# Convolutions of all batches moved into the front, expert regions with gated rows, and attention of all batches as one pipeline with the softmax product on GpSimd

## The chip, the cores and the metric

One core of a Trainium2 chip runs the whole kernel in one launch. The metric is the device time of one launch in microseconds; lower is better. The kernel before takes 1000.91 us, the median of 3 runs (998.48 to 1002.52).

## What is computed

Four batches of 512 tokens with 512 channels are normalised per token. Two results are added to the input: an attention behind a convolution, and a mixture of eight experts of which each token uses two. Cut to what matters:

```python
xn = layernorm(x)                                    # (4, 512, 512)
qkv = conv1d(xn, conv_w, taps=3) + conv_b            # 3 x 128 channels: q, k, v
qh, kh, vh = q @ wq + bq, k @ wk + bk, v @ wv + bv   # 16 heads of 64, blocks of 128 tokens
s = where(causal, (qh / 8) @ kh.T, -1e9)             # per head and block 128 x 128
o = softmax(s) @ vh
attn = (o @ wo + bo) @ proj_w + proj_b
w = top-2 of softmax(xn @ gate_w.T), made to sum to 1
ffn = sum over the two experts e of w[e] * ((silu(xn @ w1[e].T) * (xn @ w3[e].T)) @ w2[e].T)
return x + attn + ffn
```

## The kernel before

All large products are made of three fp32r matmuls (`three_passes`, L83): the operands are split into a rounded part ("hi", ACT or POOL) and the rest ("lo", DVE or POOL), and hi\*hi, hi\*lo and lo\*hi are added in PSUM. One such group with 512 columns is called a triple below. Transposes and the small products of the attention are plain fp32.

The kernel is three blocks, each ended by all engines together, and each engine's order is written out by hand.

- `front` (from L643): loads x (L700), normalises tile by tile on DVE (`norm`, from L885; its last instruction is L910), transposes tiles on PE and sends them through the router (L792, one 8-row product for each 128x128 part). It then computes the convolution of batch 0 (`pe_conv`, 36 triples in three units of 12), the routing on DVE (L931 to L1012), and the whole attention of batch 0, between whose steps PE computes the convolution of batch 1 (`pe_fill`). The weights of the convolution and the projections are split by ACT (L291) and POOL (L300). When the routing is known, POOL scatters rows to the expert regions in DRAM: 15 indirect DMAs of zeros (L754) and 32 of rows (L758). The result of batch 0 goes to DRAM (`base`, L1023).
- `experts_block` (from L1026): 39 tiles of 128 rows in a loop. PE does `up` (48 matmuls), `transpose_act`, `transpose_rows` of the next rows and `down` of the tile before (19 matmuls, the last is L1203). ACT copies the result (`store_y`, L1263) and stores it. POOL splits the next expert's weights while PE works. The first expert is split by ACT and DVE at the start of the block (L1078, L1085). At the end POOL splits again the convolution's and the projections' weights (L1156) for the last block.
- `back` (from L1354): batches 1 to 3, one after the other. For each: 24 projection triples (`pe_proj`), then 8 steps of attention (`pe_steps`). A step is one block of 128 tokens and 8 heads. In the first two batches the rows of the next batch are read again, transposed and convolved between the steps. POOL gathers for each tile of tokens the two expert rows, multiplies them with the gates (L1435) and adds them (L1432 to L1440).

One step of attention: PE computes scores (L459), DVE masks them (L547) and takes the negative maximum (L552), ACT takes the exponentials with their sums (L512), DVE inverts the sums (L559) and multiplies the 128x1024 exponentials by them (`scale`, L561), PE transposes (L471), DVE copies the transposed part out of PSUM (L574), PE multiplies with the values (L496), and ACT copies that (L522). Three buffers `s` go round (`RINGS`). From a batch's sixth step on PE also does the products with `wo` (L618); the output product (L625) stands at the end of the batch, and DVE adds the rest (L1522).

Of the kernel before, what the change touches and what calls it, by code (L numbers as in the profile page):

```python
# [12 lines left out]
P = 128  # L29
# [14 lines left out]
LEAST_TILES = TOPK * TOK // P  # L44
SPARE = EXPERT_TILES - LEAST_TILES
SLOTS = EXPERT_TILES * P
NPAD = NE + SPARE
DUMP = SLOTS

# [6 lines left out]


# [4 lines left out]
RAWW = max(c for c, _ in PIECES)  # L62
TAPS, PROJ = 3, 3
NO = W * PROJ
HP = H // 2
GH = 8
GP = GH // 2
STEPS = TPB * H // GH
LP = LEN + 2
RINGS = 3  # L70
LATE = STEPS - TPB + 1
OUT_BANKS = (1, 2, 5, 7)
FILL_BANKS = (7, 7, 3)
TAKE = (1, LATE, STEPS - 1)
NP = 2 * HP + 2 * TPB
NV = 2 * TPB
COLUMNS = PROJ + 2 * HP + 1
WSPLITS = TAPS + PROJ

FILL = [(0, 6), (0, 6), (1, 6), (1, 4), (1, 2), (2, 6), (2, 4), (2, 2)]  # L80

# [24 lines left out]

def build(nc, x, conv_w, columns, wq, wk, wv, bv, wo, proj_w, proj_b, gate, experts, out):
    xn_d = nc.dram_tensor("xn_rows", [TOK, DM], F32, kind="Internal").ap()
    xg_d = nc.dram_tensor("dispatched_rows", [SLOTS + NPAD * P, DM], F32, kind="Internal").ap()
    y_d = nc.dram_tensor("expert_rows", [SLOTS, DM], F32, kind="Internal").ap()  # L110
    base_d = nc.dram_tensor("first_attention", [LEN, DM], F32, kind="Internal").ap()
    ctx = ExitStack()
    with ctx:
        def keep(name, shape, dt=F32):
            return ctx.enter_context(nc.sbuf_tensor(name, shape, dt))


        t = dict(
            ident=keep("ident", [P, P]),
            slot=keep("slot", [P, TOPK, NT], I32),  # L120
            gates=keep("gates", [P, TOPK, NT]),
            tile_waits=keep("tile_waits", [1, EXPERT_TILES], I32),
            tile_slots=keep("tile_slots", [1, EXPERT_TILES], I32),
            released=keep("released", [1, NE + 1], I32),


            qkvh=keep("second_qkvh", [P, PROJ, LEN], F32R),
            qkvl=keep("second_qkvl", [P, PROJ, LEN], F32R),

            columns=keep("columns_s", [P, COLUMNS]),  # L130
            bvb=keep("bvb", [P, H * DH]),
            shared_at=aligned(nc.sbuf_base),

            shared=keep("shared", [P, 2, RAWW]),
        )


        t["first_raw"] = nc.alloc_sbuf_tensor_at("first_raw", [P, PIECE_AT[FIRST]], F32, offset=nc.sbuf_base)

        t["cw_at"] = aligned(nc.sbuf_base) + 4 * (2 * HP * LEN + HP * W + 2 * DM)  # L140
        t["pw_at"] = t["cw_at"] + 4 * (2 * TAPS * DC * NO + 2 * DC * LP + TPB * H * DH + HP * LEN)
        t["cw"] = nc.alloc_sbuf_tensor_at("last_cw", [P, 2, TAPS * DC, NO], F32R, offset=t["cw_at"])
        t["pw"] = nc.alloc_sbuf_tensor_at("last_pw", [P, PROJ, 2, H * DH], F32R, offset=t["pw_at"])
        for slot, at, size in ((1, t["cw_at"], 2 * TAPS * DC * NO), (3, t["pw_at"], 2 * PROJ * H * DH)):
            assert nc.sbuf_base + 4 * slot * WCOLS <= at and at + 4 * size <= nc.sbuf_base + 4 * (slot + 1) * WCOLS

        t["base_stored"] = [ctx.enter_context(nc.semaphore(f"base_stored{i}")) for i in range(2)]
        t["y_stored"] = ctx.enter_context(nc.semaphore("y_stored"))
        t["first_loaded"] = ctx.enter_context(nc.semaphore("first_loaded"))
        banks = [ctx.enter_context(nc.psum_tensor(f"bank{i}", [P, 512], F32)) for i in range(8)]  # L150
        weights = (conv_w, columns, wq, wk, wv, bv, wo, proj_w, proj_b)
        front(nc, t, banks, x, gate, weights, experts, xn_d, xg_d, base_d)
        experts_block(nc, t, banks, experts, (conv_w, wq, wk, wv), xg_d, y_d)
        back(nc, t, banks, x, weights, xn_d, y_d, base_d, out)


class Attention:

    def __init__(self, nc, ctx, t, banks, weights, name, first):
        def sb(what, shape, dt=F32):
            return ctx.enter_context(nc.sbuf_tensor(name + what, shape, dt))

        def sem(what):  # L170
            return ctx.enter_context(nc.semaphore(name + what))

        self.nc, self.banks, self.ident, self.weights = nc, banks, t["ident"], weights

        qk_at = aligned(nc.sbuf_base)
        self.qk = sb("qk", [P, 2, HP, LEN])
        self.wo_s, self.pj_s = sb("wo_s", [P, HP, W]), sb("pj_s", [P, DM])
        self.pjb_at = aligned(nc.sbuf_base)
        self.pjb = sb("pjb", [P, DM])
        cw_at = aligned(nc.sbuf_base)  # L180
        cw = sb("cw", [P, 2, TAPS * DC, NO], F32R)
        self.xTh, self.xTl = sb("xTh", [P, DC, LP], F32R), sb("xTl", [P, DC, LP], F32R)
        if not first:
            self.vh, self.oT = sb("vh", [P, TPB, H * DH]), sb("oT", [P, HP, LEN])
# [1380 lines left out]
```

## Time and profile before

| | us |
|---|---|
| three runs | 1002.52, 1000.91, 998.48 |
| median | 1000.91 |
| span of the profiled execution, first to last instruction | 994.9 |
| median minus that span | 6.0 |

The profiled execution's own time is not told apart from the three runs; its span is 994.9 us, and 3.6 to 7.6 us lie around it if it is one of them. The page gives 93% of the span to PE, 49% to POOL, 42% to DVE and 33% to ACT. In the line of 40 slices PE stands at nine tenths or more nearly everywhere, with its low slices at the very start, at the seventh and eighth slice (between the front and the experts) and at the last six. A busy PE is not PE at its peak: matmuls overlap, so the time between two starts is its pace, and the sums below use that.

### The profile page before, as it was taken

To read this page: it belongs to the slowest core of one execution; us is meant where nothing else is said; L and a number is where in the kernel's file an instruction comes from. 1 tells how busy PE (TensorE), PEld (TensorE's weight loads), DVE (VectorE), ACT (ScalarE), POOL (GpSimd) and SP (SyncE) were. 2 spreads that over 40 slices of the span, in tenths; PEclk is the share of its full clock that TensorE was granted. 3 is DMA by queue.
4 is the path that set the end of the run, shared out by engine and by line. 5 is a ranking of instruction groups with operands and counts; after the bars stand their busy time and mean duration, and the time that the engine had idled before them with its cause. 6 is when DMAs were issued, how large, how long until landed. Compare 5 with 4: busy or idle time off the path is not lost. (4 is left out here: it accounts for less than half of the span.)

```text
span 994.9 us, 17826 instructions
## 1 busy us (share of the span) xinstructions
PE 924.4 (93%) x5592; PEld 805.9 (81%) x5593; DVE 414.2 (42%) x740; ACT 326.9 (33%) x905; POOL 488.0 (49%) x347
## 2 busy tenths in 40 slices
PE   3699997899999999999999999999979899899877
PEld 2477775899999999999999999999967687677655
DVE  6835883512221222122222212221216864983793
ACT  4315662422221222122212222221215544552483
POOL 3505760570921912909309275450005775776675
PEclk9899999899999999999999999999999999999999
DMA  9303547351531521534314344231005025112311
GB/s 340 107 19 138 202 182 273 125 177 32 170 107 42 171 95 45 179 95 152 125 38 168 103 139 138 67 102 42 22 32 170 22 65 190 42 42 95 117 44 64
DMA packets 41824, 111.35 MB, mean 112 GB/s; under 512 B 4864, under 2 KB 9984, under 8 KB 41792
## 3 DMA queue, kind: packets, MB, share of 16 engines
q1 hardware_dynamic: 22128, 64.52, 19.1%
q0 software_dynamic: 7280, 23.86, 7.1%
q10 hardware_dynamic: 12384, 22.55, 6.9%
q8 instruction: 19, 0.31, 0.1%
q14 instruction: 13, 0.11, 0.0%
HBM read 81.03 MB, written 29.88 MB: 111 GB/s over the span
## 5 line engine op out<-in xcount | busy, mean ns | idle before, releaser
L86 PE MATMUL bank<-whi,xTh 128*128 x624 | 218.8, 351 | 3.5 <-DVE xTl L1319 3.5
L88 PE MATMUL bank<-whi,xTl 128*128 x624 | 215.5, 345 | 0.0
L87 PE MATMUL bank<-wlo,xTh 128*128 x624 | 215.0, 345 | 0.0
L1078 POOL CAST whi<-shared 128x1536 fp32r<-128x1536 f32 (+2 forms) x49 | 67.5, 1378 | 237.3 <-PE bank L1203 197.0
L1314 DVE TENSOR_TENSOR act<-silu,bank 128x384 f32<-128x384 f32 x78 | 43.0, 551 | 301.8 <-PE bank L1190 301.7
L1085 POOL TENSOR_TENSOR wlo<-shared,whi 128x1536 fp32r<-128x1536 f32 (+1 forms) x42 | 150.9, 3593 | 3.4
L1256 ACT ACTIVATE silu<-bank 128x384 f32<-128x384 f32 x78 | 39.4, 505 | 275.1 <-PE bank L88 275.1
L86 PEld LDWEIGHTS bank<-whi,xTh 128*128 128x128 f32 x624 | 118.2, 189 | 6.3 <-issue 4.2
L87 PEld LDWEIGHTS bank<-wlo,xTh 128*128 128x128 f32 x624 | 118.3, 190 | 2.5
L88 PEld LDWEIGHTS bank<-whi,xTl 128*128 128x128 f32 x624 | 117.8, 189 | 0.6
L86 PE MATMUL bank<-whi,aTh 128*128 x234 | 95.4, 408 | 3.0 <-DVE aTh L1329 3.0
L88 PE MATMUL bank<-whi,aTl 128*128 x234 | 92.5, 395 | 0.0
L87 PE MATMUL bank<-wlo,aTh 128*128 x234 | 92.3, 394 | 0.0
L512 ACT ACTIVATE b_s<-b_s,b_nmax 128x128 f32<-128x128 f32 x192 | 74.3, 389 | 25.2 <-DVE b_nmax L552 25.1
L1263 ACT ACTIVATE ysb<-bank 128x512 f32<-128x512 f32 x39 | 23.3, 598 | 155.1 <-PE bank L1203 155.1
L1435 POOL TENSOR_SCALAR ye<-ye,gate 128x512 f32<-128x512 f32 x32 | 52.1, 1634 | 25.4 <-DMA ye<-expert_rows,idx 25.4
L1311 DVE TENSOR_TENSOR act<-silu,bank 128x128 f32<-128x128 f32 x39 | 11.3, 289 | 108.1 <-ACT silu L1256 108.1
L86 PEld LDWEIGHTS bank<-whi,aTh 128*128 128x128 f32 x234 | 44.0, 188 | 11.8 <-issue 3.2
L88 PEld LDWEIGHTS bank<-whi,aTl 128*128 128x128 f32 x234 | 43.9, 188 | 10.3
L87 PEld LDWEIGHTS bank<-wlo,aTh 128*128 128x128 f32 x234 | 44.1, 188 | 9.0
L1426 POOL DMA_INDIRECT ye<-expert_rows,idx x32 | 35.3, 1102 | 18.1 <-POOL gate L1423 13.2
L305 POOL MEMSET b_mask<- 128x128 f32 x1 | 0.2, 204 | 83.9 <-POOLq L1030 83.9
(245 smaller groups left out, 1728.8 us busy)
## 6 DMA issues: line engine op xcount, KB each, us to landing
shared<-in_experts SPq DMA_DIRECT2D x28, 768.0 KB, 4.3
shared<-in_experts SPq DMA_DIRECT2D x14, 832.0 KB, 4.4
xrow<-dispatched_rows ACTq DMA_DIRECT2D x39, 256.0 KB, 2.7
expert_rows<-ysb ACTq DMA_DIRECT2D x39, 256.0 KB, 2.0
xb<-in_x SPq DMA_DIRECT2D x4, 1024.0 KB, 8.2
first_raw<-in_experts SPq DMA_DIRECT2D x4, 768.0 KB, 8.7
res<-in_x SPq DMA_DIRECT2D x12, 256.0 KB, 3.8
out<-res SPq DMA_DIRECT2D x12, 256.0 KB, 2.3
```

The source lines that it names most:

```text
L86: nc.tensor.matmul(out, hi, rhi, start=first, stop=False)
L87: nc.tensor.matmul(out, hi, rlo, start=False, stop=False)
L88: return nc.tensor.matmul(out, lo, rhi, start=False, stop=last)
L512: last = self.nc.scalar.activation(self.s[:, g % RINGS, j, :], self.s[:, g % RINGS, j, :], ACT.Exp, bias=self.nmax[:, g % RINGS, j:j + 1], ...
L1078: return eng.activation(dst, src, ACT.Copy) if eng is nc.scalar else eng.tensor_copy(dst, src)
L1085: return eng.tensor_tensor((wlo if i < NPC - 1 else whi)[rows, at], source(i, half, rows), whi[rows, at].bitcast(F32), ALU.subtract)
L1256: s.activation(silu[:, f0:f0 + f], (hA1, hB1)[part][:, 0:f], ACT.Silu).then_inc((siluA, siluB)[part], 1)
L1263: s.activation(ysb[:], yP[:], ACT.Copy).then_inc(y_copied, 1)
L1311: v.tensor_tensor(act[:, FF - FLAST:].rearrange("p (r c) -> p r c", c=FLAST), silu[:, FF - FLAST:FF].unsqueeze(1).to_broadcast(four), hB3[ ...
L1314: v.tensor_tensor(act[:, f0:f0 + f], silu[:, f0:f0 + f], (hA3, hB3)[part][:, 0:f], ALU.mult)\
L1426: g.indirect_dma_start(ye[:, k, :], None, y_d[:, :], bass.IndirectOffsetOnAxis(ap=idx[:, k:k + 1].bitcast(U32), axis=0))\
L1435: g.tensor_scalar(ye[:, k, :], ye[:, k, :], gate[:, k:k + 1], None, ALU.mult).then_inc(scaled, 1)
```

## The change

- The front computes the convolutions of all four batches, in 12 units of 12 triples, each cut in three parts between which transposes and router products stand. The transposed rows serve both the convolution and the router; the router's weights are two rows of 8 in one 128x128 operand (`g128`), used with 512 columns. No attention is left in the front. The split results go to DRAM (`qkv_d`), those of batch 0 stay in SBUF. ACT and DVE split the convolution's weights; POOL splits nothing there.
- Rows for experts have 513 entries: the gate stands in the last one. Each expert has a fixed region of 2176 rows, so rows can be sent as soon as the ranks are known. Zero rows go out by eight plain DMAs of SP instead of 15 indirect ones. A tile's first row is read from a table (`tile_rows`) by ACT.
- In the expert block DVE writes `y * gate + proj_b / 2` in one instruction instead of ACT's copy. So POOL's multiplications by gates and its addition of the bias fall away later. The convolution's weights are not split again.
- The last block is one pipeline of 32 half-head steps (a step: 8 heads of one block of 128 tokens) with 96 projection triples: 20 before the loop, then three in each step. POOL does `scale` for each step, one gather and one addition.

```diff
-NPAD = NE + SPARE
-DUMP = SLOTS
-
+REGION = TOK + P
+DUMP = NE * REGION
+ROW = DM + 1
+STEPS = HALVES * TPB
+S_BANKS, PT_BANKS, PV_BANK, FILL_BANKS, OUT_BANK = (0, 1), (4, 5), 6, (2, 3), 7
+EARLY = 8
```

PE's order in the front:

```diff
+            for i in range(TPB):
+                transpose_x(i)
+            for p in range(UNITS * PARTS):
+                if p == 3:
+                    router(0)
+                if p == 4:
+                    transpose_x(4)
+                    transpose_x(5)
...
+                if p == 13:
+                    transpose_logits(3)
+                if p == 17:
+                    ranks()
+                conv(p)
```

DVE's order in the front, up to the third part of the weights:

```diff
+            norm(0)
+            norm(1)
+            for i in range(TPB):
+                lo_x(i)
+            lo_cw(0)
...
+            norm(2)
+            lo_cw(1)
+            lo_conv(0)
+            lo_x(4)
+            lo_x(5)
+            norm(3)
+            lo_x(6)
+            lo_x(7)
+            lo_cw(2)
```

POOL's scatter in the front:

```diff
+            pool.wait_ge(routed, 1)
+            for k in range(TOPK):
+                if k:
+                    pool.wait_ge(sent, 16 * NT * k)
+                g.tensor_copy(xb[:, :, DM], gates[:, k, :]).then_inc(gate_placed, 1)
+                pool.wait_ge(gate_placed, k + 1)
+                for i in range(NT):
+                    g.indirect_dma_start(xg_d[:, :],
+                                         bass.IndirectOffsetOnAxis(ap=slot[:, k, i:i + 1].bitcast(U32), axis=0),
+                                         xb[:, i, :], None).then_inc(sent, 16)
```

DVE's result of a tile in the expert block:

```diff
+            def biased_y(n):
+                d.wait_ge(y_done, n)
+                d.wait_ge(gate_kept, n)
+                if not isinstance(n, int) or n > 1:
+                    d.wait_ge(y_stored, (n - 1) * 16)
+                v.scalar_tensor_tensor(ysb[:], yP[:], t["tile_gates"][:, bass.ds(n - 1, 1)], t["half_pjb"][:],
+                                       ALU.mult, ALU.add).then_inc(y_copied, 1)
```

The last block: the product on POOL, and the loops of POOL, PE and DVE:

```diff
+            def scale(st):
+                pool.wait_ge(inv_ready, st + 1)
+                g.tensor_tensor(s[:, st % RINGS], s[:, st % RINGS],
+                                rinv[:, st % 2, :].unsqueeze(2).to_broadcast([P, GH, P]), ALU.mult).then_inc(p_scaled, 1)
...
+            for st in range(STEPS):
+                n, k = st // 2, st % 2
+                if st + 1 < STEPS:
+                    scale(st + 1)
+                if n + 1 < NT:
+                    gather(n + 1, k)
+                add(n, k)
+                if st in (3, 11):
+                    load_qkv(2 + st // TPB // 2)
...
+            for g in range(STEPS):
+                wo, outs = at_step(g)
+                if g + 3 < STEPS:
+                    scores(g + 3)
+                if outs is not None:
+                    widen(outs)
+                if triple_at(g, 0) is not None:
+                    project(triple_at(g, 0))
+                values(g)
+                if triple_at(g, 1) is not None:
+                    project(triple_at(g, 1))
+                if wo is not None:
+                    mix(wo)
+                if g + 1 < STEPS:
+                    transpose_p(g + 1)
+                if triple_at(g, 2) is not None:
+                    project(triple_at(g, 2))
...
+            for g in range(STEPS):
+                outs = at_step(g)[1]
+                pT_copy(g)
+                if g + 1 < STEPS:
+                    inverse(g + 1)
+                if g:
+                    kv_copy(triple_at(g - 1, 2))
+                if g + 3 < STEPS:
+                    mask_scores(g + 3)
+                kv_copy(triple_at(g, 0))
+                if g + 3 < STEPS:
+                    max_scores(g + 3)
+                if outs is not None:
+                    finish(outs)
+                kv_copy(triple_at(g, 1))
```

`mix` is the product with `wo`, `widen` the one with `proj_w`. For the first 12 tiles of tokens `mix` comes in steps 5, 7, 9 and so on and `widen` in the step behind it; those of the last four come in steps 29 to 31 and after the loop. `project` waits until the copy of the triple two before it has freed its bank.

## Rows read from the trace of the kernel before

**Rows 1.** Windows by stage: stretch, length, busy us (instructions) of each engine, PE clock, DMA.

```profile
0.00:55.30 55.30, 30.36 (x208) 20.99 (x209) 38.27 (x81) 21.64 (x35) 20.86 (x28) 0.94 0.58 210
55.30:169.30 114.00, 108.97 (x704) 86.52 (x703) 67.83 (x145) 49.44 (x166) 49.53 (x47) 0.99 0.42 161
169.30:743.50 574.20, 563.70 (x3042) 523.81 (x3042) 136.77 (x280) 130.95 (x241) 250.03 (x110) 0.99 0.32 104
743.50:994.90 251.40, 221.40 (x1641) 174.55 (x1640) 171.29 (x234) 124.85 (x463) 167.54 (x162) 0.98 0.27 85
```

**Rows 2.** Timeline, a router tile (start, length, form, count); window with 72 convolution matmuls.

```profile
48.09 1.04 PE L792 MATMUL bank<-rT,gTf 128*8 128x128 f32 x8
...
55.30:72.10 16.80, 16.80 (x74) 13.71 (x74) 7.54 (x30) 2.28 (x3) 0.00 (x0) 1.00 0.00 1
```

**Rows 3.** Timeline, DVE in the front: norm of a group, and one under POOL's work.

```profile
6.40 2.47 DVE L892 BATCH_NORM_STATS2 stats<-xb 128x6 f32<-128x512 f32 x4 [6.40 <-DMA xb<-in_x]
13.11 1.91 DVE L910 TENSOR_SCALAR xb<-xb,mv,rstd 128x512 f32<-128x512 f32 x4
19.55 8.14 DVE L910 TENSOR_SCALAR xb<-xb,mv,rstd 128x512 f32<-128x512 f32 x4
```

**Rows 4.** Timeline, DVE routing: its first operation and the last before the ranks.

```profile
55.45 0.29 DVE L931 TENSOR_REDUCE col<-bank 128x16 f32<-128x128 f32 x1 [8.12 <-PE bank L800]
67.71 0.22 DVE L961 TENSOR_TENSOR upto<-before 128x64 f32<-128x64 f32 x1
```

**Rows 5.** Groups by line and form, the scatter of rows: busy, mean ns, idle before.

```profile
L758 POOL DMA_INDIRECT dispatched_rows<-xb,slot x32 | 34.9, 1091 | 9.8 <-issue 9.8
```

**Rows 6.** Timeline, the slowest scatter, and PE's turn from experts to the last block.

```profile
141.81 2.00 POOL L758 DMA_INDIRECT dispatched_rows<-xb,slot  x1 [0.31 <-issue]
...
743.11 0.40 PE L1203 MATMUL bank<-whi,aTh 96*128 x1
745.97 0.47 PE L86 MATMUL bank<-second_qkvh,last_pw 128*128 128x512 f32 x1 [2.46 <-POOL b_xTl L313]
```

**Rows 7.** Timeline, PE: a product with wo, and one step with convolution between.

```profile
146.61 1.95 PE L618 MATMUL bank<-f_oT,f_wo_s 128*128 128x128 f32 x16
...
871.34 1.09 PE L496 MATMUL bank<-b_pT,b_vh 128*64 128x128 f32 x16 [0.55 <-DVE b_pT L574]
...
873.22 0.48 PE L86 MATMUL bank<-b_xTh,last_cw 128*128 128x512 f32 x1
...
875.46 1.16 PE L459 MATMUL bank<-b_qk 64*128 64x128 f32 x16
...
879.66 1.09 PE L496 MATMUL bank<-b_pT,b_vh 128*64 128x128 f32 x16 [0.15 <-DVE b_pT L574]
```

**Rows 8.** Groups by line and form, DVE, from 743.5 us on.

```profile
L552 DVE TENSOR_REDUCE b_nmax<-b_s 128x8 f32<-128x1024 f32 x24 | 29.3, 1220 | 0.8
L574 DVE COPY b_pT<-bank 128x512 f32<-128x512 f32 x40 | 25.9, 680 | 11.5 <-PE bank L471 11.5
```

**Rows 9.** Groups, POOL: a two-input operation of 1024 columns, and the gathers.

```profile
L300 POOL TENSOR_TENSOR f_pw<-f_pwf,f_pw 128x1024 fp32r<-128x1024 f32 x3 | 7.2, 2409 | 2.0 <-ACT f_pw L291 2.0
...
L1426 POOL DMA_INDIRECT ye<-expert_rows,idx x32 | 35.3, 1102 | 18.1 <-POOL gate L1423 13.2 <-issue 4.6 <-DMA alsob<-first_attention 0.3
```

**Rows 10.** One line's durations in ns (least/median/most): DVE's product, POOL's addition.

```profile
L561 DVE TENSOR_TENSOR b_s<-b_s,b_rinv x24: 1224/1238/2476, 771.0 to 974.2; 128x1024 f32<-128x1024 f32 x24
L1440 POOL TENSOR_TENSOR res<-res,ye x12: 1265/1282/2147, 763.9 to 986.2; 128x512 f32<-128x512 f32 x12
```

**Rows 11.** Timeline, DVE's product while POOL adds.

```profile
951.54 2.48 DVE L561 TENSOR_TENSOR b_s<-b_s,b_rinv 128x1024 f32<-128x1024 f32 x1
...
951.65 1.27 POOL L1432 TENSOR_TENSOR res<-res,b_pjb 128x512 f32<-128x512 f32 x1
```

**Rows 12.** Timeline, the end: PE's last product with values, DVE's last addition.

```profile
981.78 1.09 PE L496 MATMUL bank<-b_pT,b_vh 128*64 128x128 f32 x16
...
991.78 0.69 DVE L1522 TENSOR_TENSOR res<-bank,res 128x512 f32<-128x512 f32 x1 [2.68 <-PE bank L625]
```

More of the change, by code:

```diff
@@ L643, in front @@
-def front(nc, t, banks, x, gate, weights, experts, xn_d, xg_d, base_d):
+        base = aligned(nc.sbuf_base)
+        t["base"] = base
+        t["first_raw"] = nc.alloc_sbuf_tensor_at("first_raw", [P, PIECE_AT[FIRST]], F32, offset=base)
+        quarter = [base + 4 * WCOLS * i for i in range(5)]
+        t["quarter"] = quarter
+        hi_quarter, lo_quarter = Placed(nc, quarter[1], quarter[2]), Placed(nc, quarter[3], quarter[4])
+        t["pw"] = hi_quarter("pw", [P, PROJ, 2, H * DH], F32R)
@@ new lines, in _ @@
+            hi_x(7)
+            hi_cw(2)
+            hi_conv(1)
+            copy_lT(1)
+            hi_x(8)
+            hi_x(9)
+            deviations(4)
+            hi_x(10)
+            hi_x(11)
+            hi_conv(2)
+            copy_lT(2)
+            for i in range(12, 16):
+                hi_x(i)
+            hi_conv(3)
+            copy_lT(3)
+            a.wait_ge(shifted, 1)
+            s.activation(prob[:], work[:], ACT.Exp).then_inc(exp_done, 1)
+            for u in range(4, UNITS):
+                hi_conv(u)
@@ L1347, in _ @@
             tile(0, before=False)
-            with d.Fori(1, EXPERT_TILES - 1) as n:
+            tile(1)
+            with d.Fori(2, EXPERT_TILES - 1) as n:
                 tile(n)
@@ L1408, in _ @@
+            for i in range(TPB):
+                sp.wait_ge(out_stored[i], 16 * (NT // TPB))
         @block.gpsimd
@@ new lines, in scores @@
+            def scores(st):
+                half, k = st // TPB, st % TPB
+                if k == 0:
+                    pe.wait_ge(q_ready, (half + 1) * GP)
+                    pe.wait_ge(k_ready, (half + 1) * GP)
+                if st >= 1:
+                    pe.wait_ge(masked, st)
+                tok = slice(k * P, (k + 1) * P)
+                for pr in range(GP):
+                    for par in range(2):
+                        rows = slice(DH * par, DH * (par + 1))
+                        last = nc.tensor.matmul(banks[S_BANKS[par]][:, pr * P:(pr + 1) * P], qk[rows, half % 2, 0, pr, tok],
+                                                qk[rows, half % 2, 1, pr, tok], start=True, stop=True)
+                last.then_inc(s_done, 1)
```

1396 lines of the change are left out of this document (594 added, 802 removed).

## The prediction

> **What bounds the kernel now.** I read the line of forty slices first, then windows cut at the turns between the blocks [rows 1]. The experts, 169.3 to 743.5 us, have PE busy for 563.7 of 574.2 us and every other engine under half: that stretch is PE's and the change leaves its products alone. The time to be won lies in the other three windows, 55.3, 114.0 and 251.4 us long, together 420.7 us. In the first PE is busy for 30.4 us and DVE for 38.3 us. There the timeline of DVE shows why: four normalisations of 512 columns take 1.91 us, and 8.14 us where POOL splits weights at the same time [rows 3]. No convolution runs until 55.3 us. In the last window PE is busy for 221.4 of 251.4 us, but busy overstates PE: its pace says what the work is worth. A convolution matmul costs 16.80/72 = 0.233 us [rows 2], a triple 0.70. Among small products nine cost 875.46 - 873.22 = 2.24 us, so a triple 0.75; values and transposes of a step cost 873.22 - 871.34 = 1.88, scores 1.16 [rows 7].
>
> **Front.** The first load is half as large as the one that lands at 6.40 us [rows 3]; I take 4.5. From load to normalised rows a group of four needs 13.11 + 1.91 - 6.40 = 8.6 us with another group's statistics (about 2.5) inside, 6.1 alone; a group of two about 4.1. Two such groups: 12.7 us. Four hi/lo copies through two banks add 3.5, the first third of the convolution's weights (1536 columns, hi on ACT, then lo on DVE; DVE's two-input operation is 1.22 us for 1024 [rows 10], so 1.8, and I take 1.5 for ACT) the rest: the convolution starts at 19 us in place of 55.3. From there it is PE's sum. 432 matmuls by 0.233: 100.7. The router: 32 matmuls of 512 columns, 7.5 (before: 16 tiles by 1.04 [rows 2] = 16.6). Transposes of the other 12 tiles, 4 each by 1.03/8 (eight span 1.03 at most [rows 7]): 6.2. Small transposes and ranks: 2. A start at the lower clock: 2 (the first window's clock is 0.94 [rows 1]). One stall: the third part of the weights stands on DVE behind two copies, the norm of group 3 (about 6.5 us) and two more copies, and comes about 4 us after PE has finished unit 2. Sum: 19 + 100.7 + 7.5 + 6.2 + 2 + 2 + 4 = 141.4; with the last copies and the turn of the block, 144. What must hide beneath: routing. The last logits are there near 78 us; the chain from the first operation to the ranks took 12.5 us [rows 4] and four parts of 2.8 us stand on PE before `ranks`, so the row numbers come at 93. The scatter took 34.9 + 9.8 = 44.7 us for 32 [rows 5]; with one wait for landing between the gates (3 us) it ends at about 141. It is hidden with 3 us to spare: a slower scatter shows one to one. The 15 indirect DMAs of zeros are off POOL; eight plain ones stand on SP, which has nothing else then. SP's stores of q, k, v pass behind the loads of the first expert; they are only needed by POOL's first split, 15 us into the next block. Gain of the front: 169.3 - 144 = 25.
>
> **Experts.** Same 39 tiles, same matmuls, 574.2/39 = 14.7 us each. ACT gives up the copy and takes one column's copy, a register load and a wait; DVE takes the copy. DVE's new wait for `y_done` stands ahead of the next tile's product, which needs PE's following 24 matmuls first (over 4 us), and its own busy share here is 136.8/574.2 [rows 1]; ACT's wait for the gate holds only the load of rows that are used a tile later. I book 0; if the cover were gone the copy of about 0.7 us would cost 39 x 0.7 = 27. The convolution's three splits fall away at the end, under PE's cover. Experts end at 718. The turn was 745.97 - 743.51 = 2.5 us and waited for POOL's constants [rows 6]; without them 1.5.
>
> **Last block.** Before the loop: 20 triples, three scores, one transpose. Two banks serve the triples, so two triples need one triple and a copy of 0.7 to 0.75, about 0.78 each: 15.6 + 3.4 + 1.0 + 1 for the first heads' copies = 21. In the loop PE needs per step 2.24 + 1.88 + 1.16 = 5.3, and from step 5 half of a `mix` (1.95 with its tail [rows 7]; 1.75 as pace, an estimate) and of a `widen` (0.9, my estimate: 512 fp32 columns as two passes of a triple's matmul, about 0.47 each), so 6.7. DVE needs two transposed parts, two masked parts and two copies by 0.68, the maximum 1.22 [rows 8], the inverse and half an addition, 6 x 0.68 + 1.22 + 0.2 + 0.35 = 5.85. ACT was the least busy of the four here (124.9 of 251.4 us for 24 steps [rows 1], 5.2 a step with everything) and stays behind them. POOL's product is not in this trace. The nearest row is its two-input operation of the same 1024 columns, 2.41 us [rows 9]; below, a gain over it is excluded, since the same form has the same number of elements and twice the least addition of 512 gives 2.53 [rows 10]; so 2.4; above, the slowest addition took 2.147/1.265 = 1.7 times the least [rows 10], so 4.1. I take 2.41, the same form. A step of POOL is then 2.41 + 0.83 (13.2/16, the wait ahead of a gather) + 1.10 + 1.28 + 0.2 = 5.8 [rows 9, 10]. It is below PE's 6.7. The ring behind it is as long: transposes 1.03, copies 1.36, inverse 0.2, product 2.41, four handovers 0.4 = 5.4. So steps 0 to 4 go by DVE, 5 x 5.8 = 29; steps 5 to 24 by PE, 20 x 6.7 = 134; steps 25 to 31 have no triples left and go by POOL, 7 x 5.8 = 41. The end: before, from the last values to DVE's last addition, 991.78 + 0.69 - 981.78 = 10.7, plus 2.4 to the span's end [rows 12, 1]; now one `mix` less stands there, 10.5 in all. Stalls between engines in fixed order: the step of 8.32 us held 0.56 + 0.15 of idle PE [rows 7]; with shorter turns I book 0.2 a step, 6.4. Sum: 21 + 29 + 134 + 41 + 10.5 + 6.4 = 242. What the three starts and ends of batches cost before goes into one, and so 251 us for three batches' attention and two convolutions become 242 for four batches' attention.
>
> A row bears on the product's neighbours: DVE's product took 2.48 us where POOL's addition of 1.27 ran inside it [rows 11], 1.22 + 1.27, as if it stood still meanwhile. The Trainium skill (SBUF — State Buffer, "Who interferes with whom") states that a DVE instruction with two SBUF inputs and a GpSimd instruction that reads SBUF exclude each other, while one with at most one SBUF input goes free. This trace agrees. The new loop gives DVE no operation with two SBUF inputs (masks, copies and additions read PSUM), so by the rule POOL's product keeps its 2.41.
>
> **The time.** 144 + 574 + 1.5 + 242 = 962 us of span. The median stands 6.0 over the span before; 968.
>
> **Rivals.** (1) *POOL's product takes the bound, slower.* No row has an operand repeated along a row on POOL. If the repeated factor doubles the product to 4.8, POOL's step is 8.2 and the ring 7.8; 32 x 8.2 + 21 + 10.5 = 294, time 1020. It decides from 32 steps of (1006 - 968 + 210)/32 = 7.75 us, a product of 4.4 on. Against it: the rows above end at 4.1. At 4.1 the time is 998. Chance 0.11. (2) *The product's surcharge goes onto the path in full.* DVE's product has 1.24 in the middle [rows 10], POOL's 2.41: if each step is longer by the difference, 32 x 1.17 = 37, time 1005, no change. For it: product, transposes and copies form a ring; against it: PE's 6.7 is longer than that ring. The Trainium skill (GPSIMD Engine Reference, "Engine selection") says that GpSimd is about two times slower at two-input elementwise work and recommends VectorE. By that rule this part of the change is a loss; the trace's ratio agrees. Chance 0.06. (3) *The scatter sets the front's end.* Single ones took 2.00 us [rows 6]; at that price 32 x 2.3 + 96 + 2 = 172 in place of 144, time 996. Chance 0.04. (4) *Coupling.* Stalls as large per step as in the step of 8.32 (0.7 to 0.8): 18 us more, 986. For it: four engines within 1.5 us of each other in one fixed order. Chance 0.14. (5) *The front starts later,* as loads or norms come late and the convolution begins at 30: 979. Chance 0.07. (6) Forecast: 0.58, its own range 952 to 984.
>
> A measurement of this kernel tells about 0.5% from no change. Faster: 0.58 + 0.14 + 0.07 = 0.79. Same: (2) and (3), 0.10. Slower: 0.11. The range must leave out (1) and half of (2); the low end is the sum without stalls and cold start (968 - 12) and 6 for what I may have counted twice: 950 to 996.
>
> **What would show it.** Right: the convolution's first matmul near 19 us; DVE's normalisations at 0.5 us each; experts' windows of the same length; POOL's product near 2.4 us; PE's step 6.7 us between `values` in the middle and 5.8 at the end. Wrong: a product over 4 us with PE waiting for it, the last scatter after PE's last convolution, experts' tiles longer than 14.7 us in the mean.

## The result: the gain is 5 us, not 33

The kernel after takes 994.48 us, the median of six runs (991.71 to 995.66), beside 999.69 us for the kernel before in the same comparison. The ratio is 0.9944, with an interval of 0.9925 to 0.9963. The forecast was 968.0. The profiled execution of the kernel after took 994.07 us and has a span of 992.1 us.

Windows of the kernel after, cut behind the last convolution of the front, where ACT takes up the first expert's weights (2.8 us ahead of PE's first transposes) and at the end of the experts (columns as in [rows 1]):

```profile
0.00:143.50 143.50, 123.38 (x550) 99.85 (x551) 65.07 (x195) 26.86 (x45) 24.09 (x46) 0.99 0.51 143
143.50:181.00 37.50, 0.00 (x0) 0.00 (x0) 0.53 (x1) 0.00 (x0) 10.89 (x12) 0.53 0.82 200
181.00:757.00 576.00, 565.46 (x3042) 525.80 (x3042) 165.97 (x319) 111.79 (x242) 236.21 (x105) 0.99 0.32 105
757.00:992.00 235.00, 222.49 (x1856) 170.25 (x1856) 170.86 (x273) 144.88 (x593) 135.15 (x98) 0.99 0.27 83
```

The second line is the whole story. For 37.5 us PE and ACT do nothing and DVE next to nothing; POOL runs twelve instructions, the last of the scatter among them, and the DMA engines are busy for 0.82 of the time. The forty slices of the page show the same hole at the seventh digit:

```profile
PE   3899970499999999999999999999997899999997
...
PEclk9999995699999999999999999999999999999999
DMA  7003999253251351441512515261101032422222
```

The timeline of the kernel after, PE, at that hole, and ACT's load that ends it (start, length, operation, idle time before it and its cause):

```profile
178.41 2.55 ACTq L864 DMA_DIRECT2D xrow<-dispatched_rows  x1
...
183.80 1.12 PE L789 MATMUL bank<-ident,xrow 128*128 128x128 f32 x4 [41.28 <-DMA xrow<-dispatched_rows]
```

PE has finished the front at 183.80 - 41.28 = 142.5 us and waits 41.3 us for the first tile of expert rows. Before, the same wait was there too, but 5.44 us long: the experts' window began at 169.3 us [rows 1] and the first transposes of rows at 173.28. ACT loads the tile at 178.41, in the first moments of the next block, and that block can't begin before the last scatter has landed. The scatter's own timeline on POOL:

```profile
91.77 0.21 POOL L296 COPY xb<-gates 128x16 f32<-128x16 f32 x1 [87.86 <-DVE padrowi L607]
...
111.76 0.97 POOL L299 DMA_INDIRECT dispatched_rows<-xb,slot  x1 [0.30 <-issue]
137.15 0.21 POOL L296 COPY xb<-gates 128x16 f32<-128x16 f32 x1 [24.41 <-DMA dispatched_rows<-xb,slot]
...
156.77 0.97 POOL L299 DMA_INDIRECT dispatched_rows<-xb,slot  x1 [0.30 <-issue]
```

The issues are quick, 0.97 us and 0.30 us of gap for each; those of [rows 5] took 1.09 in the mean. It is the landing that is late: 24.41 us after the sixteenth issue POOL may write the second gates, and the thirty-second, issued at 156.77, lands 16.9 us later, at 173.7. The next block begins 3.5 us behind that landing, and ACT's load stands 1.2 us behind its start. From issue to landing one of these DMAs took 4.7, 16.2 and 25.3 us (least, median, most; landings are told apart by the order of issue).

### The profile page after: what moved, and what is told of

The parts are those of the page before. It is cut to its first block and busy times, and to the rows that moved or that the text cites. A ratio compares the mean times of both kernels' runs of the same rounds, so it can differ in the third digit from the quotient of the medians.

```text
span 992.1 us, 17360 instructions
## 1 busy us (share of the span) xinstructions
PE 911.3 (92%) x5448; PEld 795.9 (80%) x5449; DVE 402.4 (41%) x786; ACT 283.5 (29%) x880; POOL 406.3 (41%) x260
## 5 line engine op out<-in xcount | busy, mean ns | idle before, releaser
L1220 ACT ACTIVATE s<-s,nmax 128x128 f32<-128x128 f32 x256 | 98.9, 391 | 4.1 <-DVE nmax L1287 4.1
L1074 POOL TENSOR_TENSOR s<-s,rinv 128x1024 f32<-128x1024 f32 x32 | 60.7, 1897 | 80.2 <-DVE rinv L1291 80.2
L961 DVE SCALAR_TENSOR_TENSOR ysb<-bank,tile_gates,half_pjb 128x512 f32<-128x512 f32 x39 | 29.3, 751 | 126.7 <-PE bank L824 126.7
L1059 POOL DMA_INDIRECT ye<-expert_rows,y_slot x32 | 31.8, 994 | 105.4 <-DMA expert_rows<-ysb 100.7
L65 PE MATMUL bank<-xT,cw 128*128 128x512 f32 x144 | 58.8, 408 | 7.8 <-DVE cw L513 7.8
L789 PE MATMUL bank<-ident,xrow 128*128 128x128 f32 x156 | 23.9, 277 | 41.3 <-DMA xrow<-dispatched_rows 41.3
L67 PE MATMUL bank<-xT,cw 128*128 128x512 f32 x144 | 58.2, 404 | 0.0
L66 PE MATMUL bank<-xT,cw 128*128 128x512 f32 x144 | 58.1, 403 | 0.0
L1296 DVE COPY pT<-bank 128x512 f32<-128x512 f32 x64 | 41.2, 685 | 36.0 <-PE bank L1137 35.2
## 6 DMA issues: line engine op xcount, KB each, us to landing
qkv_parts<-staged SPq DMA_DIRECT2D x9, 512.0 KB, 24.4
```

Of the source, the lines that this page charges most:

```text
L65: nc.tensor.matmul(out, hi, rhi, start=first, stop=False)
L66: nc.tensor.matmul(out, hi, rlo, start=False, stop=False)
L67: return nc.tensor.matmul(out, lo, rhi, start=False, stop=last)
L1059: g.indirect_dma_start(ye[:, n % 2, k, :], None, y_d[:, :], bass.IndirectOffsetOnAxis(ap=y_slot[:, k, n:n + 1].bitcast(U32), axis=0))\
L1074: g.tensor_tensor(s[:, st % RINGS], s[:, st % RINGS], rinv[:, st % 2, :].unsqueeze(2).to_broadcast([P, GH, P]), ALU.mult).then_inc(p_scale ...
L1220: last = sc.activation(s[:, st % RINGS, j, :], s[:, st % RINGS, j, :], ACT.Exp, bias=nmax[:, st % RINGS, j:j + 1], accum_out=rsum[:, st % ...
```

## Experiments: the hole

Three causes could be told apart: the size of a row (513 entries, 2052 bytes); the volume, since the zeros, the expert weights, the stores of q, k, v and the rows now go out in the same 50 us; and the wait between the two choices, which holds back the second sixteen. The kernels of this part and the next were measured in four groups, and in these the kernel before took 999.69, 1000.19, 999.09 and 1000.33 us; so times of different groups can be set beside each other to about 1 us.

**Rows of 512 entries.** The gate overwrites channel 511, so the experts compute with one wrong channel; the shape of all work stays.

```diff
-ROW = DM + 1
+ROW = DM
+GATE = DM - 1
...
-                g.tensor_copy(xb[:, :, DM], gates[:, k, :])...
+                g.tensor_copy(xb[:, :, GATE], gates[:, k, :])...
...
-  s.activation(..., xrow[:, DM:ROW], ACT.Copy)
+  s.activation(..., xrow[:, GATE:GATE + 1], ACT.Copy)
```

> The rows sent to the experts and the zero rows have 512 entries (2048 bytes) in place of 513; the gate overwrites the last channel, so one channel of each row and with it the output is not the reference's. Everything else, its order too, is the changed kernel. Theory A (rows of 2052 bytes make the DMA engines slow, whatever else they carry): the scatter's first half lands near 115 us instead of 137, the hole in PE's work between the front and the experts (143 to 181 us) shrinks from 39 to under 12 us, time 962 to 970. Theory B (too much is asked of the DMA engines in one stretch: 4.7 MB of expert weights, 2.1 MB of zeros, 8.4 MB of rows, 3.1 MB of q, k, v): the bytes change by 0.2%, so the hole stays over 30 us, time 990 to 996. Theory C (the wait between the two scatters, for the gate's column): same as B.

Measured: 964.62 us. The hole shrank from 41.3 to 13.4 us.

**Rows of 528 entries**, 2112 bytes, the sixteen behind the channels being the gate and 15 zeros.

```diff
-ROW = DM + 1
+ROW = DM + 16
...
+            g.memset(xb[:, :, DM:ROW], 0.0).then_inc(tails, 1)
...
-  s.activation(..., xrow[:, DM:ROW], ACT.Copy)
+  s.activation(..., xrow[:, DM:DM + 1], ACT.Copy)
```

> Rows have 528 entries (2112 bytes, a multiple of 64), the gate stands in entry 512 as before and 15 entries are zeros. Computes all of it. If theory A is right and what counts is where a row starts and ends: hole under 14 us, time 963 to 972, faster than both kernels. If what counts is that a row is longer than 2048 bytes: hole as in the changed kernel, time 990 to 996. Theories B and C: 992 to 998, since 3% more bytes are sent.

Measured: 968.62 us (968.07 to 969.39, four runs), ratio 0.9692 with an interval of 0.9667 to 0.9717. Rows that are 60 bytes *longer* save 26 us. In this kernel's timeline POOL waits 9.87 us between the choices, and PE 14.26 us for the first tile:

```profile
124.44 0.21 POOL L299 COPY xb<-gates 128x16 f32<-128x16 f32 x1 [9.87 <-DMA dispatched_rows<-xb,slot]
...
158.26 1.12 PE L792 MATMUL bank<-ident,xrow 128*128 128x128 f32 x4 [14.26 <-DMA xrow<-dispatched_rows]
```

The windows from 94 to 118 and from 118 to 144 us show what the DMA engines did (the last two columns are their busy share and GB/s), first for the kernel after:

```profile
94.00:118.00 24.00, 24.00 (x105) 19.43 (x104) 8.32 (x38) 1.80 (x3) 14.47 (x15) 1.00 1.00 296
118.00:144.00 26.00, 24.52 (x106) 19.64 (x105) 2.98 (x4) 2.32 (x4) 5.07 (x6) 1.00 1.09 205
```

and for rows of 528:

```profile
94.00:118.00 24.00, 24.00 (x105) 19.46 (x104) 9.33 (x40) 1.99 (x3) 15.78 (x16) 1.00 0.93 359
118.00:144.00 26.00, 26.00 (x113) 20.84 (x111) 2.25 (x3) 2.06 (x3) 14.79 (x16) 1.00 0.97 373
```

A share above 1 shows that the times of packets overlap in this count; it means no more than full. In both kernels the engines are full all the time. With rows of 2052 bytes they move 205 GB/s in the second stretch, with rows of 2112 bytes 373. So a busy share of 1.0 says nothing of how much is moved; share and GB/s have to be read together. The queues show that it isn't the scatter alone. These are the DMA queues from 94 to 144 us (packets, MB, share of 16 engines), after and then rows of 528:

```profile
q1 hardware_dynamic: 2348, 8.19, 71.5%
q0 software_dynamic: 1280, 4.20, 32.8%
```

```profile
q1 hardware_dynamic: 2880, 10.16, 53.5%
q0 software_dynamic: 2400, 8.11, 41.3%
```

Of the 16 engines over 50 us, a megabyte of the scatter's queue took 0.328 x 800 / 4.20 = 62 us of one engine's time, and 41 with rows of 528. A megabyte of the other queue took 70 and 42. That queue carries the zeros, which have the row's size too, but also expert weights and stores, which don't. The loads of weights in it landed after 18.5 us in place of 12.7. The trace's single packets say the same of the stores: from 118 to 144 us a packet of 4096 bytes of q, k, v took 384 ns in the mean, and 162 with rows of 528. The landings are medians of the same window, after and then rows of 528:

```profile
first_raw<-in_experts SPq DMA_DIRECT2D x4, 768.0 KB, 18.5
```

```profile
first_raw<-in_experts SPq DMA_DIRECT2D x4, 768.0 KB, 12.7
```

**Without the wait.** The gate column is written once, so the second choice carries the gates of the first, and the second sixteen follow at once. Rows are of 513 entries.

```diff
-                if k:
-                    pool.wait_ge(sent, 16 * NT * k)
-                g.tensor_copy(...); pool.wait_ge(gate_placed, k + 1)
+                if k == 0:
+                    g.tensor_copy(...); pool.wait_ge(gate_placed, k + 1)
```

> The gate's column is written once and both scatters go out without the wait between them, so the second expert's rows carry the first one's gate. Theory C (the wait of 24 us between the halves of the scatter is what makes the hole): the last rows are issued near 133 us and the experts start some 20 to 24 us earlier, time 970 to 974. Theories A and B: the DMA engines are busy all the time from 94 to 170 us and the bytes stay, so the rows land less than 6 us earlier, time 986 to 994.

Measured: 994.77 us; PE's wait is 39.92 us. The wait of 24.4 us between the choices was worth nothing, because the DMA engines had work throughout it (share 1.01 from 94 to 144 us, 243 GB/s): rows sent earlier only stand longer in the queue.

**Less volume.** Six of the stores of q, k, v are left out (3.1 MB of the 19.0 MB that go between 94 and 172 us, 244 GB/s for 78 us), and the last block loads the second batch's q, k, v for the others.

```diff
-            for u in range(2 * PROJ, UNITS):
-                store_qkv(u)
...
-                g.dma_start(t["qkv"][b % 2][:], qkv_d[b]...)
+                g.dma_start(t["qkv"][b % 2][:], qkv_d[1]...)
```

> The six stores of q, k, v of batches 2 and 3 (3.1 MB) are left out and the last block loads those of batch 1 in their place. Theory B (volume): 3.1 of 18.3 MB less in the stretch from 94 to 172 us, so it ends 13 us earlier and the time is 978 to 983. Theory A: the stores have rows of 4096 bytes and are not what is slow; less than 8 us, time 984 to 992. Theory C: 992 to 994.

Measured: 989.10 us, PE's wait 38.05 us. A sixth of the volume brings 5 us against 26 to 30 for the row's size. The expectation of theory B, 978 to 983, isn't met: the last scatter lands 4.0 us earlier (169.7 us for 173.7) and not 13. To leave out the zeros, 2.1 MB, wasn't tried, as the experts read them.

**Which side.** In SBUF the rows stand 2112 bytes apart, the zero rows too, and only 2052 of each are sent, to DRAM rows of 2052.

```diff
-        xb = rest("xb", [P, NT, ROW])
+        xb = rest("xb", [P, NT, DM + 16])
-                                         xb[:, i, :], None)
+                                         xb[:, i, 0:ROW], None)
```

> Against the changed kernel only the source in SBUF is changed: its rows stand 2112 bytes apart, 2052 of them are sent, and the rows in DRAM stay 2052 bytes apart. Computes all of it. Theory A1 (what is slow is the DRAM side: rows that start and end at odd places there): as the changed kernel, hole 36 to 41 us, time 990 to 996. Theory A2 (the SBUF side, rows that start at odd places in a partition): as with 528 entries, 965 to 971.

Measured: 997.85 us, PE's wait 42.59 us, landings 3.9, 16.8 and 24.3 us. Aligning the rows in SBUF changes nothing. The cause lies in what is sent or in where it lands in DRAM. The two weren't separated: 2052 bytes sent to DRAM rows of 2112 wasn't tried.

**How much is enough.** The edit of rows of 528, with `DM + 8`, `DM + 4` and `DM + 2`:

```diff
-ROW = DM + 16
+ROW = DM + 8        # then DM + 4, DM + 2
```

> Rows of 520 entries (2080 bytes, a multiple of 32 and not of 64) in SBUF and DRAM, gate in entry 512, seven zeros behind. Computes all of it. If 32 bytes are enough: 965 to 971 as with 2112 bytes. If 64 bytes are what counts: 985 to 996.

> Rows of 516 entries (2064 bytes, a multiple of 16 and not of 32) in DRAM and SBUF, gate in entry 512, three zeros behind. Computes all of it. If a multiple of 16 bytes is enough: 964 to 970, as 2080 bytes gave. If DRAM rows must start and end at 32 bytes: 985 to 998, a hole of over 30 us before the experts.

> Rows of 514 entries (2056 bytes, a multiple of 8 and not of 16), gate in entry 512, one zero behind. Computes all of it. If 8 bytes are enough and only rows at odd multiples of 4 bytes are slow: 964 to 971. If rows must keep to 16 bytes: 985 to 998, the first scatter lands in 15 us or more.

| entries | bytes | time | PE's wait | scatter to landing, least/median/most |
|---|---|---|---|---|
| 513 (after) | 2052 | 994.48 | 41.28 | 4.7 / 16.2 / 25.3 |
| 514 | 2056 | 970.94 | 17.06 | 2.8 / 6.6 / 13.0 |
| 516 | 2064 | 968.85 | 15.06 | 2.7 / 6.2 / 11.6 |
| 520 | 2080 | 966.63 | 14.13 | 2.7 / 6.7 / 11.6 |
| 528 | 2112 | 968.62 | 14.26 | 2.7 / 6.8 / 11.5 |
| 512 | 2048 | 964.62 | 13.39 | 2.7 / 5.9 / 11.7 |

(513 and 528 are medians of six and four runs, the others single runs, so that of the last five rows only 514's may stand apart, by its wait.) The step lies between 2052 and 2056 bytes, and no large power of two is needed: 2056 is a multiple of 8 bytes and of nothing larger, and the median landing of its scatters is within a microsecond of that of 2048. But 2052 is the only slow size that was tried. All fast ones are multiples of eight bytes; that every size off them is slow is not shown.

The Trainium skill (DMA: Bandwidth & Descriptors, "How a descriptor splits into AXI transactions") splits a transfer at boundaries of 256 bytes and lets one that starts off such a boundary pay for the bytes before its start. By that rule, as an estimate, rows of 2056, 2064 and 2080 bytes would cost about what rows of 2052 do, since nearly all of them (all but one in 32, 16 and 8) start off the boundary as well. The measurements differ: those three land after 6.2 to 6.7 us and 2052 after 16.2. Why 2052 bytes, an odd number of four-byte words, are dear is open here.

**What is left of the hole.** From rows of 528, the gate column is written in two halves with a semaphore each, so that each half of the second choice waits only for the same half of the first, issued eight DMAs earlier.

```diff
+                    h = i // (NT // 2)
+                    if i % (NT // 2) == 0:
+                        if k:
+                            pool.wait_ge(sent[h], 16 * NT // 2)
+                        g.tensor_copy(xb[:, part, DM], gates[:, k, part])...
```

> From the kernel with rows of 528 entries: the gate's column is written in two halves of eight tiles, and the second scatter of the first eight tiles waits for these alone, not for all 16. Computes all of it. With fast rows the wait of 9.9 us between the scatters is what puts the last row behind PE's last convolution (144.7 us); without it the last row is issued near 134 us and the front ends with PE. Expected: experts' first load 4 to 6 us earlier, time 962 to 965. If it is the volume in the engines that now sets the end (7.3 us from the last issue to the next block), less than 2 us: 966 to 969.

> The kernel with the scatter in two halves, with rows of 2080 bytes in place of 2112. Computes all of it. 1.5% fewer bytes in the full engines: 961 to 965, the same as with 2112 within what can be told apart.

Measured, with 528 entries: 965.05 us (961.46 to 966.65, four runs), ratio 0.9651 (0.9624 to 0.9678), and with 520 entries 965.93 us, ratio 0.9655 (0.9620 to 0.9691). In the trace of the first, of an execution of 961.46 us, POOL no longer waits between the choices:

```profile
102.63 0.20 POOL L303 COPY xb<-gates 128x8 f32<-128x8 f32 x1
113.01 0.21 POOL L303 COPY xb<-gates 128x8 f32<-128x8 f32 x1
123.43 0.20 POOL L303 COPY xb<-gates 128x8 f32<-128x8 f32 x1
...
153.71 1.11 PE L796 MATMUL bank<-ident,xrow 128*128 128x128 f32 x4 [11.44 <-DMA xrow<-dispatched_rows]
```

The last issue moves from 144.08 to 132.85 us, 11 us earlier, and PE's wait falls by 3 us only. The DMA engines have a share of 0.98 and move 377 GB/s from 94 to 144 us, so what was issued earlier waited there: the last scatter lands 10.4 us after its issue, at 143.3 us; with rows of 528 and the one wait it was 2.8 us and 146.9. ACT's first load starts 3.6 us earlier, where 4 to 6 were expected.

That is 1.0 us after PE has done its last convolution, so nearly all of the 11.4 us that are left stand behind the scatter: 4.4 us until ACT issues its load in the next block, and 6.1 from there to PE's transposes. With the one wait the 14.3 us are 2.9, 4.3 and 7.0. The load itself has become longer. These are ACT's first loads of a tile in the kernel before, with rows of 528, and with rows of 528 in two halves:

```profile
169.33 0.41 ACTq L1239 DMA_DIRECT2D xrow<-dispatched_rows  x1
```

```profile
151.23 4.58 ACTq L867 DMA_DIRECT2D xrow<-dispatched_rows  x1
```

```profile
147.65 3.65 ACTq L871 DMA_DIRECT2D xrow<-dispatched_rows  x1
```

In every changed kernel this first issue takes 2.5 to 4.6 us, and each later one on ACT's queue 0.3 to 0.4, as all of them did before. In the new order ACT first reads the tile's row from the table, so its load stands 1.2 us behind SP's loads for the next expert, with which it went out at once before (169.33 and 169.34 us). Whether that is the cause wasn't tried.

With 3.5% under the kernel before, the two kernels with halves (965.05 and 965.93 us, not to be told apart) are the fastest of the study that keep the gate in a column of its own.

## Experiments: the softmax product on POOL

The hole hides whether the change's second half pays, so both kernels here start from rows of 528 and are held against its 968.62 us (span 966.2).

**The product back on DVE**, behind the inverse.

```diff
-            def scale(st):            # on POOL
-                pool.wait_ge(inv_ready, st + 1)
-                g.tensor_tensor(s[...], s[...], rinv[...].to_broadcast([P, GH, P]), ALU.mult)
+                d.wait_ge(inv_ready, st + 1)      # on DVE, behind the inverse
+                v.tensor_tensor(s[...], s[...], rinv[...].to_broadcast([P, GH, P]), ALU.mult)
```

> From the kernel with rows of 528 entries: the softmax product goes back to DVE, behind the inverse of its step, and POOL keeps gathers and additions. Computes all of it. Theory D (DVE is the tightest engine of the loop beside PE): DVE's step is 5.85 + 1.24 = 7.1 and more where POOL's additions stop it, above PE's 6.77, so 12 to 30 us slower than 968.6: 980 to 998. Rival (the chain through the product counts, not the engine's sum: DVE's product is 0.7 us shorter than POOL's): 963 to 970.

**The product twice on POOL**, so the result is divided by the sum twice.

```diff
+                g.tensor_tensor(s[...], s[...], rinv[...], ALU.mult).then_inc(twice, 1)
+                pool.wait_ge(twice, st + 1)
                 g.tensor_tensor(s[...], s[...], rinv[...], ALU.mult).then_inc(p_scaled, 1)
```

> From the kernel with rows of 528 entries: POOL does the softmax product twice, one after the other, so its output is not the reference's and its price 3.8 us in place of 1.9. It measures the rival of the prediction (POOL's product takes the bound). By the ring (transposes 1.03, copies 1.36, inverse 0.2, product 3.8, handovers 0.6: 7.0) the step goes from 6.8 to 7.0 or 7.3 in the middle and by 1.9 in the last seven: 982 to 998. If the product had been hidden in full, in the last seven steps too: 966 to 972. If it were on the path in full: 32 x 1.9 = 61, 1029.

Measured: 980.32 us with DVE's product, 984.66 us with two on POOL, each a single run and each near the low end of its first range. The groups by line, rows of 528 and then the product on DVE:

```profile
L1077 POOL TENSOR_TENSOR s<-s,rinv 128x1024 f32<-128x1024 f32 x32 | 60.7, 1897 | 80.2 <-DVE rinv L1294 80.2
L1299 DVE COPY pT<-bank 128x512 f32<-128x512 f32 x64 | 41.2, 685 | 36.0 <-PE bank L1140 35.3
```

```profile
L1288 DVE TENSOR_TENSOR s<-s,rinv 128x1024 f32<-128x1024 f32 x32 | 41.4, 1293 | 1.1
L1294 DVE COPY pT<-bank 128x512 f32<-128x512 f32 x64 | 41.0, 681 | 16.0 <-PE bank L1132 16.0
```

An engine that takes 60.7 us for a job wins over one that takes 41.4, because POOL had 80.2 us of idle time ahead of it and DVE has hardly any: from 731 to 940 us DVE is busy for 188.15 us with the product and for 161.67 without it. The move to POOL is worth 11.7 us (the product on DVE is a single run); in the traces the last block takes 234.2 us with it and 248.0 without. The Trainium skill (GPSIMD Engine Reference, "Engine selection") calls GpSimd about two times slower at two-input elementwise work and recommends VectorE. Here the ratio is 1.90/1.29 = 1.5, and the advice doesn't hold in this loop, since it weighs the two durations and not who has time.

Doubling POOL's product adds 61 us of work and 16 us of time. The twenty middle steps, which hold half a `mix` and half a `widen` each besides their triples, absorb it almost wholly: 137.9 us for 136.0. The first five, without these, take 34.9 us for 27.6, and the six steps behind the triples 39.4 for 30.6: there PE waits for POOL, as once here,

```profile
941.69 1.97 PE L1144 MATMUL bank<-ident,s 128*128 128x128 f32 x8 [2.27 <-POOL s L1081]
```

and a step takes 6 to 7 us in place of 5. By rival (1)'s formula a product of 3.8 us gives POOL a step of 7.2 us and the last block 32 x 7.2 + 21 + 10.5 = 262 us; it took 982.9 - 730.7 = 252.2, for 234.2 with one product. Its mechanism is there, cheaper than it was priced, and from somewhere between 1.9 and 3.8 us on.

## Why the prediction was wrong, step by step

The same four terms, from the positions in PE's timeline. The forecast's 144 us for the front are 141.4 to PE's last convolution and 2.6 for the last copies and the turn of the block. Its 574 us for the experts begin ahead of the load of the first rows, as [rows 1] do, and that load took 173.28 - 169.3 = 4.0 us. Both are put to the wait here.

| term | forecast | after | rows of 528 |
|---|---|---|---|
| front, until PE has done its last convolution | 141.4 | 142.5 | 144.0 |
| wait for the first expert rows | 6.6 | 41.3 | 14.3 |
| experts and turn | 571.7 | 574.1 | 573.7 |
| last block | 242 | 234.2 | 234.2 |
| span | 962 | 992.1 | 966.2 |
| around the span | 6.0 | 2.0 | 2.2 |

Before, PE's wait was the 5.44 us in front of the line at 173.28. The last row of the table was mis-sized too: in each run for which time and span are both on record, of the kernel before as well, the time is 1.5 to 2.2 us over the span. The 6.0 set the median against the span of an execution that was quicker than it.

**Front, until PE is done: right.** The forecast let the convolution start at 19 us and stand about 4 us for the third part of the weights. Both are in the timeline of the kernel after (PE, idle time and its cause in brackets):

```profile
19.14 0.76 PE L65 MATMUL bank<-xT,cw 128*128 128x512 f32 x1 [3.90 <-DVE cw L513]
...
45.91 0.50 PE L65 MATMUL bank<-xT,cw 128*128 128x512 f32 x1 [3.88 <-DVE cw L513]
```

A normalisation takes 0.5 us (two in 1.00 us), the value expected once POOL splits no weights beside it [rows 3]; the row numbers are there at 91.8 us for 93. Rival (5), a late start, didn't occur.

**"with one wait for landing between the gates (3 us) it ends at about 141": this step failed.** It priced the scatter by what stands on POOL, 32 issues and their gaps [rows 5], and that part held: 32 issues of 1.27 us are 40.7, for 44.7. It priced the landing between the gates with a constant of 3 us, and the landing of the last row at nothing, since it counted the scatter as hidden when its last issue had ended. Measured were 24.41 us between the gates and 16.9 us from the last issue to its landing. The step took no account of what the DMA engines had to carry meanwhile. In the window that held the old scatter they had a share of 0.42 [rows 1]. The change puts eight plain DMAs of zeros, six loads of expert weights, six stores and 32 scatters next to each other, all of which I had placed on queues and none on the engines. The forecast named each queue the work moved to ("SP has nothing else then") and stopped there.

The rows of before would have warned of it. The first window moves 210 GB/s at a share of 0.58 [rows 1], so an estimate of 362 GB/s at a full one, and the change brings 18.5 MB into the stretch behind 94 us: 4.9 of weights, 2.1 of zeros, 8.4 of rows and 3.1 of q, k, v. That is 51 us of full engines where 50 were left, with nothing to spare.

With rows of 528 the wait is 14.3 us, 7.7 more than the forecast's 6.6, and no single cause makes it:

- 2.9 us until the last scatter has landed, 146.9 us for PE's 144.0. The wait between the gates was 9.87 us for 3, while the quicker issues gave 4 back. That full engines make this wait is argued from their share (0.95, 366 GB/s from 94 to 144 us) and not shown on its own. At the end nothing queued any more: the last scatter landed 2.8 us after its issue.
- 4.3 us from there to ACT's load, for 2.6.
- 7.0 us from ACT's load to the transposes, for 4.0: the issue of 4.58 us shown above, for which the forecast had no term.

The other 41.3 - 14.3 = 27 us are the row of 2052 bytes. No row of the trace of before could show it, since no transfer there had such rows. What the forecast did wrong is that it booked the longer row at nothing, without bounds: the trace showed no transfer with such rows, and only POOL's product, which it didn't show either, was given a lower and an upper bound.

**Rival (3)** had the place, the number (996, measured 994.5) and the consequence right: ACT's load stands at 178.4 us where it let the front end at 172. Its mechanism was another, slow issues of 2.00 us [rows 6]; the issues took 0.97. I gave it 0.04 because I looked for slowness on POOL only.

**Experts: right.** From PE's first transposes of rows to the last block 574.1 us, before 745.97 - 173.28 = 572.7 [rows 6]. DVE's new wait and ACT's copy of a column stay under PE's cover, as booked. POOL's constants no longer hold the turn; PE was idle in it for 1.63 us, where the forecast had 1.5.

**Last block: 7.8 us too long.** In the timeline of the kernel after the products with values give the pace:

```profile
786.64 1.09 PE L1149 MATMUL bank<-pT,vh 128*64 128x128 f32 x16 [0.40 <-DVE pT L1296]
...
814.23 1.09 PE L1149 MATMUL bank<-pT,vh 128*64 128x128 f32 x16
...
950.23 1.09 PE L1149 MATMUL bank<-pT,vh 128*64 128x128 f32 x16
...
980.87 1.09 PE L1149 MATMUL bank<-pT,vh 128*64 128x128 f32 x16 [0.57 <-issue]
```

Steps 0 to 4 take (814.23 - 786.64)/5 = 5.5 us (forecast 5.8), the twenty with triples (950.23 - 814.23)/20 = 6.8 (6.7, and 0.2 of stall), the last six (980.87 - 950.23)/6 = 5.1 (5.8). What stands around the steps is right as well: 786.64 - 757.89 less one step is 23.3 us for 21, the end 11.2 for 10.5. So it is the steps that the forecast made too long, by 10 us: 6.4 are the allowance of 0.2 us a step for stalls (rival 4, coupling, gave even 0.7), which didn't occur. Most of the rest stands in the last steps, which it priced by POOL, product included. One product took:

```profile
L1074 POOL TENSOR_TENSOR s<-s,rinv 128x1024 f32<-128x1024 f32 x32 | 60.7, 1897 | 80.2 <-DVE rinv L1291 80.2
```

1.90 us, where the forecast had 2.41 as value and 2.4 as lower bound. "A gain over it is excluded, since the same form has the same number of elements" was wrong: the second operand here is one number repeated along 128 columns, and the product was 0.5 us shorter than the operation with two full operands [rows 9]. That row also wrote another type, so which of the two differences counts isn't settled. The upper bound was reasoned from one outlier and never mattered. All 32 lie between 1.887 and 1.901 us, beside a busy DVE. The Trainium skill (SBUF — State Buffer, "Who interferes with whom") lets a DVE instruction with at most one SBUF input, outside the two-port modes, run beside GpSimd without contention. The trace agrees. Rivals (1) and (2) didn't occur; the product's surcharge over DVE's, 32 x 0.6 = 19 us, lay almost wholly under PE's work: what the trace books to PE and its weight loads as waits for the product comes to 2.1 us at most in all 32 steps.

**Together.** Errors of opposite sign: 35 us of wait, 1 us of front and 2 us of experts too little, 8 us of last block and 4 us around the span too much. With rows of 528 the median is 968.62, nearly the forecast's own figure, but that is luck: 12 us too little in front, wait and experts were met by 8 in the last block and 4 around the span.

## What to carry to other kernels

A transfer that is moved under other work has three prices: what its issue costs on the queue's engine, what it costs the sixteen DMA engines, and when it lands. Add up the bytes that the change brings into a stretch, and set them against the GB/s of rows that already have a full DMA share, before a landing is priced at a constant. And when a field is added to a row in DRAM, the new length needs a price of its own: here one float made the scatter and the transfers around it slow, and a second one next to it mended that. The five fast lengths were multiples of eight bytes, the one slow length was not. Follow the chain past the landing as well: with the scatter almost hidden, PE still waited 11 us for the turn of the block and one load. A slower engine is the right place for work if it is the one that waits.

## What the runs showed of the hardware that was not expected

- With rows of 2052 bytes in scatter and zeros the DMA engines were full at 205 GB/s from 118 to 144 us; rows of 2048, 2056, 2064, 2080 or 2112 bytes, with all else as it was, gave 336 to 373 GB/s there at shares of 0.89 to 0.98, and scatters landed after 6 to 7 us at the median in place of 16. The layout in SBUF had no part in it. Whether it is the length or the start of a row, and whether writing or reading suffers, is open.
- The slowness spreads to transfers that have no such rows: the expert weights landed after 18.5 us in place of 12.7, and a 4096-byte packet of the stores took 384 ns in place of 162.
- A POOL product with an operand repeated along the row took 1.90 us for 128x1024; the operation with two full operands, which wrote fp32r, took 2.41.
- ACT's first DMA issue of the expert block took 0.41 us before and 2.5 to 4.6 us in the changed kernels. The cause is open.
- In the hole of 41 us the granted clock was 0.53, which is near the lower level (1.2 of 2.4 GHz), and the first ten expert matmuls behind it took 0.68 and 0.52 us where later ones took 0.34. Before, behind a gap of 5.44 us, there were fourteen such. So the long hole cost no more clock than the short one.
